# Mixture-of-experts FFN behind a top-k mixing layer: tokens sorted by expert through DRAM, one expert per block of 128 tokens

**Profile.** One profiled execution on the slowest core, in us unless ns is written; L12 is line 12 of the kernel. 1 busy time (PEld: TensorE's weight loads), 2 busy tenths in 40 slices (PEclk: granted clock), 3 DMA queues, 4 the chain that ended last, 5 costly groups with the idle time before them and its releaser, 6 DMA issues.

```text
span 178.6 us, 3637 instructions
## 1 busy us (share of the span) xinstructions
PE 167.4 (94%) x1255; PEld 155.0 (87%) x1255; DVE 125.6 (70%) x402; ACT 76.3 (43%) x189; POOL 91.1 (51%) x147
## 2 busy tenths in 40 slices
PE   7755979999999899999999999999999999999992
PEld 4413545799999899999999999999999999999992
DVE  0499998859999982899999529999985533222211
ACT  2198574256643334645333445443323333333330
POOL 1069976927987863335533633353354333533331
PEclk9999999999999999999999999999999999999999
DMA  4999950000000000001000000010000001000001
GB/s 85 280 381 415 409 200 0 4 2 0 0 6 0 2 0 4 0 0 62 0 0 4 2 0 0 0 59 0 0 0 0 0 4 59 0 4 0 0 0 59
DMA packets 5052, 9.10 MB, mean 51 GB/s; under 512 B 624, under 2 KB 2800, under 8 KB 5040
## 3 DMA queue, kind: packets, MB, share of 16 engines
q1 hardware_dynamic: 4528, 8.52, 13.4%
q10 hardware_dynamic: 512, 0.43, 0.7%
HBM read 7.90 MB, written 1.05 MB: 50 GB/s over the span
## 4 chain that ended last, share of the span: by engine, by line
PE 69%; DVE 24%; DMA 3%; POOL 1%; issue 1%; ACT 1%; ACTq 0%; POOLq 0%; DVEq 0%
PE gu_ps L258 43%; PE y_ps L278 22%; DVE left L501 8%; DVE top L492 7%; DMA gamma_in<-gamma_raw_dram 3%; DVE kept L534 2%; DVE h L584 2%; PE gu_ps L220 2%; DVE gate_prod L574 1%; PE xt_ps L236 1%; DVE stream L541 1%; PE mix_ps L228 1%; DVE xn L560 1%; POOL rstd L723 1%; DVE left L509 1%
## 5 line engine op out<-in xcount | busy, mean ns | idle before, releaser
L698 POOL TENSOR_TENSOR h_lo<-h,h_hi 128x256 fp32r<-128x256 f32 x64 | 48.0, 751 | 70.8 <-ACT h_hi L391 70.8
L387 ACT ACTIVATE silu<-gu_ps 128x256 f32<-128x256 f32 x64 | 24.5, 383 | 71.5 <-PE gu_ps L258 71.5
L258 PE MATMUL gu_ps<-xt_hi,gu_hi 128*128 128x256 f32 (+1 forms) x256 | 52.5, 287 | 0.0
L258 PE MATMUL gu_ps<-xt_hi,gu_lo 128*128 128x256 f32 (+1 forms) x256 | 51.9, 284 | 0.0
L258 PE MATMUL gu_ps<-xt_lo,gu_hi 128*128 128x256 f32 (+1 forms) x256 | 51.8, 284 | 0.0
L584 DVE TENSOR_TENSOR h<-gu_ps,silu 128x256 f32<-128x256 f32 x64 | 26.5, 416 | 34.5 <-ACT silu L387 27.0
L258 PEld LDWEIGHTS gu_ps<-xt_hi,gu_hi 128*128 128x128 f32 x256 | 40.1, 193 | 0.7 <-issue 0.7
L258 PEld LDWEIGHTS gu_ps<-xt_hi,gu_lo 128*128 128x128 f32 x256 | 40.2, 193 | 0.0
L258 PEld LDWEIGHTS gu_ps<-xt_lo,gu_hi 128*128 128x128 f32 x256 | 40.0, 192 | 0.0
L391 ACT CAST h_hi<-h 128x256 fp32r<-128x256 f32 x64 | 25.7, 401 | 11.4 <-DVE h L584 11.2
L492 DVE MAX8 top<-left 128x8 f32<-128x256 f32 x78 | 28.9, 411 | 0.3
(11 more groups left out here) (69 smaller groups left out, 146.0 us busy)
## 6 DMA issues: line engine op xcount, KB each, us to landing
stage_gu<-w_gate_up_dram SPq DMA_DIRECT2D x8, 512.0 KB, 9.4
stage_d<-w_down_dram SPq DMA_DIRECT2D x8, 256.0 KB, 9.7
out_dram<-stream SPq DMA_DIRECT2D x7, 128.0 KB, 1.7
stream<-x_dram SPq DMA_DIRECT2D x1, 768.0 KB, 8.8
stream<-x_dram SPq DMA_DIRECT2D x1, 256.0 KB, 3.1
gate_sb<-gate_w_dram ACTq DMA_DIRECT2D x1, 256.0 KB, 5.8
ctx_sb<-ctx_t_dram SPq DMA_DIRECT2D x1, 192.0 KB, 6.5
out_dram<-stream ACTq DMA_DIRECT2D x1, 128.0 KB, 1.9
```

The source lines that it names most:

```text
L258: mm = pe.matmul(gu_ps[c % RING][:, j, :], w[:, c, j, k, :], xt[:, b, k * N:(k + 1) * N], start=(n == 0), stop=(n == 3 * KD - 1))
L387: nc.scalar.activation(silu[:, c % 2, :], gu_ps[c % RING][:, 0, :], ACT.Silu).then_inc(silu_ready, 1)
L698: nc.gpsimd.tensor_tensor(h_lo[:, c % RING, :], h[:, c % RING, :], h_hi[:, c % RING, :].bitcast(F32), ALU.subtract).then_inc(h_lo_ready, 1)
```

**Timings so far.**

- time of the runs: 178.04 us median (177.99 to 179.29)
- span of the profiled execution: 178.6 us
- PE busy: 167.4 us (94%), 1255 matmuls
- DVE / ACT / POOL busy: 125.6 / 76.3 / 91.1 us
- TensorE clock granted: full in all 40 slices
- DMA: busy in the first 24 us (weights), hardly after

**Computes.**

```python
def xattn(h, adj_raw, Wq, Wk, gamma_raw):          # h: ctx (4, 256, 64); adj_raw: layernorm(x)
    sim = einsum('bhnd,bhmd->bnm', Q, K) / (sqrt(16) * 4)
    threshold = top_k(sim, 76)[0][:, :, -1:]
    A = sigmoid(sim) * (sim >= threshold)
    A = (A + swapaxes(A, -1, -2)) * 0.5
    return (1 - sigmoid(gamma_raw)) * adj_raw + sigmoid(gamma_raw) * A

def ffn(x, gate_w, w_gate, w_up, w_down):          # 1024 tokens, D 256, FF 1024, E 2
    probs = softmax(x @ gate_w.T)
    sel = argmax(probs, axis=-1)
    top_w = take_along_axis(probs, sel[:, None], axis=-1)
    h = silu(einsum('td,efd->etf', x, w_gate)) * einsum('td,efd->etf', x, w_up)
    y = einsum('etf,edf->etd', h, w_down)
    return einsum('etd,te->td', y, onehot(sel) * top_w)

x = x + xattn(ctx_512, layernorm(x), ...)          # x: (4, 256, 256)
x = x + ffn(layernorm(x), ...)
```

**Patch.** The scale of the second layernorm is moved behind the linear parts; each token gets a row in SBUF (centred x, x, rstd, half the logit margin, its id). Tokens of expert 0 are placed from the front of a DRAM scratch tensor and those of expert 1 from the back, at positions counted on TensorE (count_before) and written by two indirect DMAs per batch on GpSimd (sort_rows). After each batch, as many blocks of 128 sorted rows as are sure to be full (SEGMENTS: 1, 2, 2, and at the end 4) are loaded back, and each block is computed with the weights of one expert alone, chosen by a register. Nine blocks of 128 replace 2 x 8. The block is now stationary and 512 columns of the weights move; the hidden activations are transposed on TensorE before the down projection. In the first three segments ScalarE and GpSimd do the work on PSUM results (u_of, h_of, x_lo, h_lo, copy_y, add_y) and TensorE subtracts the high part by a matmul with minus the identity; in the last one VectorE does. Each output block is scattered by an indirect DMA to the tokens' rows (store). TensorE waits for all weight pieces before its first segment. SyncE, TensorE and their registers derive from the counts which block and expert is next (Schedule).

```diff
+    STAGE = 4
+    UNITS = TOK // P + 1
+    SORTED = UNITS * P
+    SEGMENTS = [[0], [1, 2], [3, 4], [5, 6, 7, 8]]
...
+            schedule = Schedule(sp)
+            for b in range(B):
+                n1, picks = schedule.segment(b)
+                if b == B - 1:
+                    sp.wait_ge(pad_ready, 2)
+                    hole = sp.snap(TOK - n1, min_val=0, max_val=TOK)
+                    sp.dma_start(sorted_rows[bass.ds(hole, P), :], pad[:, :]).then_inc(pad_in, 16)
+                    sp.wait_ge(pad_in, 16)
+                sp.wait_ge(sorted_in[b], 16 * R)
+                for u, (blk, _) in zip(SEGMENTS[b], picks):
+                    if u >= NUX:
+                        sp.wait_ge(out_stored[u - NUX], 16)
+                    sp.dma_start(ux[:, u % NUX, :], sorted_rows[bass.ds(blk * P, P), :]).then_inc(u_in[u], 16)
...
+            def transpose_x(u):
+                pe.wait_ge(u_in[u], 16)
+                if u:
+                    pe.wait_ge(xt_lo_ready, u)
...
+            def subtract_x(u):
+                pe.wait_ge(xt_hi_ready, u + 1)
+                pe.matmul(xt_ps[:, :], minus_ident[:, :], xt_hi[:, u % 2, :], start=False, stop=True,
+                          skip_group_check=True).then_inc(xt_left, 1)
...
                 for j in range(2):
+                    for i, (a, w) in enumerate(((xt_hi, gu_hi), (xt_hi, gu_lo), (xt_lo, gu_hi))):
+                        if g == 0 and j == 0 and i == 0:
+                            pe.wait_ge(xt_hi_ready, u + 1)
+                        if g == 0 and j == 0 and i == 2:
+                            pe.wait_ge(xt_lo_ready, u + 1)
                         for k in range(KD):
+                            at = ((g * 2 + j) * KD + k) * 512
+                            mm = pe.matmul(gu_ps[2 * (n % 2) + j][:, :], a[:, u % 2, P * k:P * (k + 1)],
+                                           w[:, bass.ds(e * GU_E + at, 512)], start=(i == 0 and k == 0),
+                                           stop=(i == 2 and k == KD - 1))
...
+            def transpose_h(n):
+                pe.wait_ge(h_ready, n + 1)
+                if n:
+                    pe.wait_ge(ht_lo_ready, n)
+                for c in range(4):
+                    mm = pe.matmul(ht_ps[:, P * c:P * (c + 1)], h[:, n % 2, P * c:P * (c + 1)], ident[:, :],
+                                   start=(c == 0), stop=(c == 3), is_transpose=True, skip_group_check=True)
...
+            def subtract_h(n):
+                pe.wait_ge(ht_hi_ready, n + 1)
+                pe.matmul(ht_ps[:, :], minus_ident[:, :], ht_hi[:, n % 2, :], start=False, stop=True,
+                          skip_group_check=True).then_inc(ht_left, 1)
...
+                for c in range(4):
+                    for i, (a, w) in enumerate(((ht_hi, d_hi), (ht_hi, d_lo), (ht_lo, d_hi))):
+                        if c == 0 and i == 0:
+                            pe.wait_ge(ht_hi_ready, n + 1)
+                        if c == 0 and i == 2:
+                            pe.wait_ge(ht_lo_ready, n + 1)
+                        mm = pe.matmul(y_ps[:, :], a[:, n % 2, P * c:P * (c + 1)],
+                                       w[:, bass.ds(e * D_E + (4 * g + c) * D, D)],
+                                       start=(g == 0 and c == 0 and i == 0), stop=(g == 1 and c == 3 and i == 2),
+                                       skip_group_check=True)
...
+                transpose_x(units[0])
+                if not late(units[0]):
+                    subtract_x(units[0])
+                for n in range(first, end + 2):
+                    if n < end:
+                        up(n, expert[n // G])
+                    ahead = n // G + 1 if n % G == G - 1 and n // G + 1 in units else None
+                    if ahead is not None:
+                        transpose_x(ahead)
+                    if first <= n - 1 < end:
+                        transpose_h(n - 1)
+                    if first <= n - 2:
+                        down(n - 2, expert[(n - 2) // G])
+                    if ahead is not None and not late(ahead):
+                        subtract_x(ahead)
+                    if first <= n - 1 < end and not late((n - 1) // G):
+                        subtract_h(n - 1)
+                    if b < B - 1:
+                        if n == (first if b == 0 else first + 2):
+                            transpose_kept(b + 1)
+                        if n == (first + 2 if b == 0 else first + 3):
+                            count_before(b + 1)
...
+            count_before(0)
+            pe.wait_ge(w_lo_ready, PIECES)
+            pe.wait_ge(sim_copied, R * B)
+            for b in range(B):
+                segment(b)
...
+            def weigh(u):
+                act.wait_ge(u_in[u], 16)
+                s = u % NUX
+                rstd = ux[:, s, RSTD:RSTD + 1]
+                nc.scalar.activation(th[:, u:u + 1], ux[:, s, MARGIN:MARGIN + 1], ACT.Tanh,
+                                     scale=rstd).then_inc(w2r_step, 1)
+                act.wait_ge(w2r_step, 2 * u + 1)
+                nc.scalar.activation(th_abs[:, u:u + 1], th[:, u:u + 1], ACT.Abs).then_inc(w2r_step, 1)
+                act.wait_ge(w2r_step, 2 * u + 2)
+                nc.scalar.activation(w2r[:, u:u + 1], th_abs[:, u:u + 1], ACT.Identity, scale=rstd,
+                                     bias=rstd).then_inc(w2r_ready, 1)
...
+            def u_of(n):
+                u = n // G
+                act.wait_ge(up_done, n + 1)
+                if n % G == 0:
+                    act.wait_ge(w2r_ready, u + 1)
+                nc.scalar.activation(u_sb[:, n % 2, :], gu_ps[2 * (n % 2) + 1][:, :], ACT.Identity,
+                                     scale=w2r[:, u:u + 1]).then_inc(u_ready, 1)
+            def h_hi(n):
+                act.wait_ge(ht_ready, n + 1)
+                if n >= 2:
+                    act.wait_ge(down_done, n - 1)
+                nc.scalar.copy(ht_hi[:, n % 2, :], ht_ps[:, :]).then_inc(ht_hi_ready, 1)
+            def h_lo(n):
+                act.wait_ge(ht_left, n + 1)
+                nc.scalar.copy(ht_lo[:, n % 2, :], ht_ps[:, :]).then_inc(ht_lo_ready, 1)
+            def copy_y(u):
+                act.wait_ge(down_done, G * (u + 1))
+                if u:
+                    act.wait_ge(o_ready, u)
+                nc.scalar.mul(y_sb[:, :], y_ps[:, :], 0.5).then_inc(y_copied, 1)
+                act.wait_ge(y_copied, u + 1)
+                act.sem_inc(y_free, 1)
...
+            def destinations(t, n):
+                dve.wait_ge(ranks_ready, t + 1)
+                dve.wait_ge(vector_step, n)
+                nc.vector.tensor_tensor(dest[:, R * t:R * (t + 1)], place[:, R * t:R * (t + 1)], mix_ps[:, 0, 0:2],
+                                        ALU.subtract).then_inc(dest_ready, 1)
+                nc.vector.tensor_copy(count1[0:1, t:t + 1], mix_ps[0:1, 0, 2:3]).then_inc(count_ready, 1)
+                if t < B - 1:
+                    step(nc.vector.tensor_scalar(earlier[:, t + 1, :], earlier[:, t, :], sel[:, R * t:R * t + 1],
+                                                 sel[:, R * t + 1:R * t + 2], ALU.add, ALU.add))
...
+            for t in range(B):
+                last = t == B - 1
+                keep_top(t)
+                kept_added = add_kept(t)
+                if t == 0:
+                    dve.wait_ge(x_rest_in, 16)
+                    stats1(R, B * R - 2)
+                elif not last:
+                    rank(t + 1, 0)
+                mixed = add_transposed(t, kept_added)
+                stats2(t, mixed)
+                placed = route(t)
+                if t == 0:
+                    n = stats1(B * R - 2, B * R)
+                    moments1(R, B * R, n)
+                    rank(1, 0)
+                elif not last:
+                    rank(t + 1, 1)
+                destinations(t, placed)
+                for n in range(2 if t else 1, 0 if last else ROUNDS):
+                    rank(t + 1, n)
...
+            def sort_rows(t):
+                pool.wait_ge(rstd2_ready, t + 1)
+                pool.wait_ge(row_ready, t + 1)
+                pool.wait_ge(dest_ready, t + 1)
+                for i in range(R * t, R * (t + 1)):
+                    nc.gpsimd.indirect_dma_start(
+                        out=sorted_rows[:, :], out_offset=bass.IndirectOffsetOnAxis(ap=dest[:, i:i + 1], axis=0),
+                        in_=rows[:, i, :], in_offset=None).then_inc(sorted_in[t], 16)
+            def h_of(n):
+                pool.wait_ge(silu_ready, n + 1)
+                pool.wait_ge(u_ready, n + 1)
+                if n >= 2:
+                    pool.wait_ge(ht_ready, n - 1)
+                nc.gpsimd.tensor_tensor(h[:, n % 2, :], u_sb[:, n % 2, :], silu[:, n % 2, :], ALU.mult).then_inc(h_ready, 1)
+            def add_y(u):
+                pool.wait_ge(y_copied, u + 1)
+                if u >= 2:
+                    pool.wait_ge(out_stored[u - 2], 16)
```

(161 more changed lines are left out.)

647 lines of the change are left out of this document (274 added, 373 removed).

**Estimate beforehand.** The prediction took the kernel before as TensorE-bound in the FFN (69% of the span). For the kernel after it summed 51 start + 87 blocks + 28 gaps + 20 clock and fill + 4 store = 190 us, put at 188, range 173 to 203.

**Effect.** The edit cost 12.7% of the run time.

The kernel after takes 201.63 us (median of 4 runs, 200.9 to 202.77) where the kernel before takes 178.66 us in the same comparison: ratio 1.127, 95% interval 1.118 to 1.136. It is 23 us slower, although TensorE's own busy time fell from 167.4 to 130.1 us. The forecast was slower as well, but by 10 us.

A forecast was written before the change was run, and what follows sets the result against it.

The forecast's parts named there:

- The start: TensorE's FFN start, after all eight weight pieces are split on GpSimd: 51 us instead of 34.
- The work of a block: TensorE work on one one-expert block of 128 tokens: 9.7 us, 87 us for all nine.
- 5.7, 2.9, 0.7 and 0.6 us: Per block on TensorE: 24 gate/up matmuls, 24 down matmuls, eight transposes, and the subtractions with the x transposes.
- The gaps: TensorE idle between segments while GpSimd finishes output and sorts through DRAM: 9.5 us for each of three, 28 us summed.
- Half clock, fill and drain: Slow first matmuls after idle stretches, and pipelines filling and draining: about 5 us for each of four segments, 20 us.
- the slow pairs at 34 us: Row of the kernel before, cited for first matmuls after idle stretches possibly running at 0.43 us a pair.
- fills that overlap: Some pipeline fill overlaps, so a little less than the 190 us sum is likely: 188 us.
- +0.6 (end): End of the kernel: the last store adds 4 us.
- The way to the other side: Sort gaps cost 5 us each, fill and clock 3 us a segment, ending near 168 us; chance of faster 0.26.

**Why the prediction was right in direction and wrong in size.**

**The main cause.** The change saves 28 us in the FFN itself (113.1 us of segments, each one a run of one-expert blocks without a gap, for 141.5) and pays 49 us for it in waits: TensorE starts the FFN at 51.7 us instead of 33.9, and stands still for 31.6 us in three gaps of 10.5 us, while a batch goes out to DRAM by two indirect DMAs and comes back. With the next batch routed earlier, in another order of the same instructions (and two added waits that keep it correct), the gaps fell to 9.9 us and the time from 201.6 to 180.3 us. With the low parts of the weights left out, the start fell to 40.05 us and the time to 191.4. With both it was 167.4 us, 7% under the kernel before, which however makes the low parts that this run leaves out; with nothing left out the earlier routing alone ends 1.2% above the kernel before. So the sorting pays in TensorE work, and what made the kernel slower is what stands ahead of and between the segments.

**The start, forecast at 51 us: right.** It measured 51.66. The forecast counted 24 parts of 1.27 us on GpSimd from 9.97 us and 10 us of other work between them. GpSimd's timeline of the kernel after shows the first sort and the last parts:

```profile
37.94 0.96 POOL L802 DMA_INDIRECT sorted_rows<-rows,dest  x1 [0.30 <-issue]
...
48.72 1.25 POOL L771 TENSOR_TENSOR d_lo<-stage_d,d_hi 128x512 fp32r<-128x512 f32 x1
```

The last part ends at 50.0 us; TensorE then takes 1.7 us in which it waits for nothing that the profile shows. By the code it reads the counts into its registers there; no run separates that.

**The work of a block, forecast at 9.7 us: right.** The terms that the forecast added, 5.7, 2.9, 0.7 and 0.6 us, come to 9.9 us and not to the 9.7 that it carried on; nine blocks would be 89 us and not 87. In the last segment, where TensorE runs without a break and VectorE does the subtractions, a block takes 9.5 us. The pitch of two 512-wide matmuls was 0.47 us, as bounded from twice the 256-wide pitch; the width itself brings nothing here.

**The gaps, forecast at 28 us together: nearly right.** They came to 31.6 us. The forecast had the right members (copy_y, add_y, the store, two indirect DMAs, the load back) and 9.5 us for them; each measured 10.5. An indirect DMA keeps GpSimd busy for 1.0 to 1.2 us with 0.3 us between two, and lands 2.6 to 3.6 us after its issue, about as long as the plain load back of 258 KB takes (2.8 us).

**Half clock, fill and drain, forecast at 5 us a segment, 20 us in all: this is the step that was mis-sized.** The segments measured 16.6, 27.0, 26.9 and 42.6 us for one, two, two and four blocks of 9.5 us: 7.1, 8.0, 7.9 and 4.6 us over, 27.6 us against 20. Half clock is 2.4 us of each, 9.5 us together, by the run in which matmuls on zeros kept TensorE busy through the idle stretches: there the segments took 14.2, 24.6, 24.6 and 40.2 us. What remains is 4.7, 5.6, 5.5 and 2.2 us. The profile puts 7.6 us of it down to waits inside the segments, above all for ScalarE's high and low parts, while the pipeline of up, transpose, parts and down runs full and empty. The rest was not taken apart; in it are the subtractions (0.24 us for each group of 512 hidden units) and the next batch's routing, which TensorE does in the first three segments and not in the last. The forecast took one round number for both effects; following one segment's last hidden group through ScalarE and GpSimd would have priced the waits.

The forecast's ground for half clock also does not hold as it was read. It took the slow pairs at 34 us in the kernel before, one every 0.43 us, for the pace after an idle stretch. TensorE had been busy for 2.70 of the 2.88 us before them (window in us: length, then busy us and count of PE, PEld, DVE, ACT and POOL, granted clock, DMA share, GB/s):

```profile
31.00:33.88 2.88, 2.70 (x7) 1.46 (x7) 2.47 (x6) 0.96 (x2) 2.88 (x4) 1.00 0.00 0
33.88:36.00 2.12, 2.12 (x11) 2.12 (x11) 1.61 (x8) 0.37 (x1) 1.91 (x1) 1.00 0.04 8
```

That slow restarts follow idle stretches came out all the same, and the run with the fill shows it; from the row that was cited it could not be known.

**The sum.** The terms came to 190 us and the forecast was put at 188 for fills that overlap; the measured start, segments, gaps and end stand one behind the other, and the four segments needed more than their terms, not less. The difference to the span of 201.0 us is +0.7 (start), -1.5 (blocks), +3.6 (gaps), +7.6 (clock, fill and drain), +0.6 (end): 11.0 us on 190. The sum also has no term for what a time has over the span: the profiled execution took 202.8 us for its span of 201.0. The wide range of 173 to 203 still held the measured time, but the slowdown came out at 23 us for a forecast of 10, since four of the five errors had one sign: 7.6 us by clock, fill and drain, 3.6 us by the gaps.

**The way to the other side, gaps of 5 us and 3 us a segment for clock and fill, at 168 us: not this kernel.** That the run with earlier routing and no low parts took 167.4 us is luck of the number: its gaps were 9.3 us together and not 15, its start 43 us and not 51, and its segments still took 110 us where this way has 99. The prediction said rightly that GpSimd issues the sort behind the last store of the segment. It did not say that this, and TensorE's late transpose, were a choice of order: VectorE had the kept part of the third and fourth batch ready and waited 14.8 and 18.4 us for TensorE's transpose.

**The clock.** In the 5.7 us behind the first idle stretch of 20.7 us the granted clock was 0.50, and two 512-wide matmuls started every 0.85 us instead of 0.47. The Trainium skill, "TensorE: Matmul & The Clock Gate", section "HAM oscillation — how this bites in real kernels", describes the same pattern of waits for a DMA after which the next tile of work starts at the lower of the two rates (1.2 and 2.4 GHz) again, in every tile. The trace agrees in all four segments: three start behind a wait for a DMA and the first behind the wait for the weights, and the granted clock was 0.50 or 0.51 in each.

**What to carry to other kernels.**

When a change cuts the work of the busiest engine and puts a dependent round trip between its pieces, price the round trip first, then look in each queue for when its inputs were ready: here the order of issue alone was worth 21 of 201 us. In this kernel the data-dependent choice of weights also turned a piecewise start ("first chunk when the first weights are split") into a wait for all of them; without the low parts the start came 12 us sooner, and a start on a part of the weights was not tried. Each segment took 4.6 to 8.0 us more than its blocks, which speaks for few long segments; another number of segments was not run.

**What the runs showed of the hardware that was not expected.**

A short idle stretch can be followed by half clock, and the fall can come after work has begun again. In the run that routed the next batch early (180.3 us), TensorE restarted at full clock after 1.53 us of idle time and fell to half 1.3 us later, until 107.9 us; after 2.06 us it was at half from 131.7 to 138.6 us. So its two short gaps spared it little of the half clock, which they had been expected to do. In a run in which matmuls on zeros filled most of the idle time, a rest of 1.1 us was followed by half clock, and rests of 1.2 and 1.3 us were not. In the run with early routing and no low parts, the restart after 1.16 us stayed at full clock and the one after 1.71 us fell to half (granted clock third from the end):

```profile
93.76:100.00 6.24, 5.78 (x27) 4.63 (x28) 2.20 (x6) 3.12 (x8) 2.30 (x3) 1.00 0.06 24
...
121.80:124.60 2.80, 2.80 (x8) 2.12 (x8) 0.00 (x0) 0.37 (x2) 0.00 (x0) 0.50 0.30 71
```

Why one short rest costs and another does not was not settled.

At the head of a trace the granted clock can read full while the matmuls run at half pace. The kernel before is shown at full clock in all 40 slices (mean 1.000), yet pairs of 256-wide matmuls start every 0.43 us until 37.0 us and every 0.24 us from there on:

```profile
36.61 0.59 PE L258 MATMUL gu_ps<-xt_hi,gu_hi 128*128 128x256 f32 x2
37.03 0.40 PE L258 MATMUL gu_ps<-xt_hi,gu_lo 128*128 128x256 f32 x2
37.27 0.40 PE L258 MATMUL gu_ps<-xt_lo,gu_hi 128*128 128x256 f32 x2
```

The same four matmuls of the similarities take 2.07 us from 20.6 us on in its trace, where the column reads 1.00, and 2.07 us from 20.4 us on in the trace of the run of 180.3 us, where it reads 0.50. So the kernel before also had a slow start, and the pace of the matmuls is the thing to read there.

A VectorE instruction can stand still beside GpSimd. The two instructions that form the kept part of a batch, from two tensors in SBUF, took 4.67 us together while GpSimd was subtracting, and 0.88 us where it was idle; GpSimd's subtractions took about 1.25 us each in that stretch, no longer than alone:

```profile
45.98 4.67 DVE L618 SCALAR_TENSOR_TENSOR kept<-sim,top,sig 128x256 f32<-128x256 f32 x2
...
77.45 0.88 DVE L618 SCALAR_TENSOR_TENSOR kept<-sim,top,sig 128x256 f32<-128x256 f32 x2
```

The Trainium skill, "SBUF — State Buffer", section "SBUF: two separate sides", states that a VectorE instruction with two SBUF inputs and a GpSimd instruction that reads SBUF take turns on one pair of ports, each holding it to its end. The trace agrees: with GpSimd's subtractions left out, the pair for the second batch took 0.88 us as well. It cost no time here, since TensorE transposed that part only at 58 us.
